# The opening of a one-core transformer decoder layer: the first batch's split queries and keys stored and loaded group by group from two queues, constants and buffer clearing moved later, twenty-eight unused products at the start, and new instruction tables

## Chip, cores and metric

The kernel runs on one core of a Trainium2 chip. The metric is device time in microseconds (us) for one execution; a run's number is the median of several executions. A profile is one more execution, taken by the hardware profiler. A core has five engines with an instruction queue each: TensorE (PE, matrix products), VectorE (DVE), ScalarE (ACT), GpSimd (POOL) and SyncE (SP, which here only starts transfers), and sixteen DMA engines that move the bytes.

## What is computed

One decoder layer with norms after each part, on x of 4 batches x 512 tokens x 128 features:

```
x = layernorm(x + self_attention(x))       # 16 heads of 8, ALiBi slopes, causal mask, softmax
x = layernorm(x + cross_attention(x, ctx)) # 16 heads, keys and values from 77 context tokens
x = layernorm(x + moe(x))                  # gate, softmax, 2 of 8 experts, 256 places an expert
```

Of the self attention: `qkv = x @ W_qkv.T`, `scores = q @ k.T * 8**-0.5 - slope * (key - query)`, masked above the diagonal, softmax, times v, times `W_o.T`. The experts are two products (128 to 512 to 128) with a GELU between, weighted and summed by token.

## The kernel before

**Order.** All work is cut into small events, and a table `ORDER` lists for each of the five engines the events that it runs, in order. The number behind an `@` in PE's list is the PSUM home that the event fills: 0 to 2 are three slots of 128 x 1024 fp32, 3 is the small bank `p_misc`. An event that fills a home waits until the event that filled it before has been emptied. Everything an engine does stands in its row's order, so an event that waits holds up all that stand behind it on its engine. Events carry their batch b (0 to 3) and, in attention, their group g (0 to 3, four heads each) and a fill f.

**Self attention, event by event.** `qk.b` on PE makes queries and keys of a batch in fp32. ACT rounds them to bf16 (the high part), and DVE's `qk2.b` makes the middle and low parts in three instructions. A score product then needs 48 rows per head (8 features x 6 products of parts), so the parts are stored to DRAM by `qst.b` on SP (six DMAs: three runs of rows for queries, three for keys, `store_runs`) and read back stacked by `ld.g.b` (four DMAs a group) into `stack_q`, `stack_k`; batches alternate between two buffers of these. `su.g.b.f` on PE makes the scores of a group in five fills for the row maxima, and DVE's `su` reduces each fill. POOL's `ss.g.b` splits the maxima into parts, PE's `sm.g.b` turns them, ACT copies them out and SP's `smx.g.b` writes them as three more rows into the stack. `se.g.b.f` on PE makes the scores again, turned and with the maximum subtracted, ACT takes the exponential, POOL's `mk` masks, and `sv.g.b.*` multiplies by the values (`vp.b`), with sums that are divided out in `so.g.b`. Then `sot`, `sop`, `snm` are output projection and norm. Cross attention has the same events with x for s (`xst`, `xld`, `xu`, `xm`, `xe`, `xv`, `xo`, `xop`, `xnm`); `ckv`, `ck2`, `cst`, `cld` prepare its keys and values once. `xlg`, `pk`, `xct`, `pl` route tokens, and `snd.b.n` on POOL sends 128 tokens each to the experts' slots.

**The opening.** SP starts the loads of weights and of all four batches of x, then `CONSTS` (cross weights, context, masks, bias), then `later` (eight constants for later parts and the constant rows of the second buffers), `tok.0`, `tok.1`, and only then `qst.0`. POOL's six `clr` events fill the experts' slots and the result rows in DRAM with fixed values (3.1 MB in all) as soon as `later` has landed, ahead of all else on POOL. `ld.0.0` waits for all six stores of batch 0 (`parts_out0`). ACT's copy for batch 1 (`qk.1`) waits for the same, since the buffer of parts is single.

**The end.** After attention the routing of batch 3 ends the chain, its sends follow on POOL, and eight experts run one after another.

Of the kernel before, what the change touches and what calls it, by code (L numbers as in the profile page):

```python
# [15 lines left out]
P = 128  # L16
B, S, D = 4, 512, 128
H, HD = 16, 8
# [1209 lines left out]
```

## Time and profile before

| | |
|---|---|
| median of 3 runs | 390.79 us (390.74 to 391.1) |
| the profiled execution | 391.31 us |
| its span, from first to last instruction | 389.6 us |
| mean granted TensorE clock | 0.788 of full speed |
| busy: PE, DVE, ACT, POOL | 265.2, 234.3, 174.1, 152.8 us |
| moved by DMA | 40.93 MB, 105 GB/s over the span |

Times in the rows are counted from the start of the span; what lies around the span is 391.31 - 389.6 = 1.7 us. The profiled execution is 0.5 us longer than the median. Busy times are sums over the whole span; what bounds a stretch is read from the stretch. A share of 1 in "DMA share" means that all sixteen engines moved packets all the time.

### The profile page before, as it was taken

The page shows a single profiled execution, that of the slowest core. Times are in us where ns is not written, and L with a number is a line of the kernel's source. Part 1 is how long each engine was busy: PE and PEld are TensorE (multiplying, and loading weights), DVE is VectorE, ACT ScalarE, POOL GpSimd, SP SyncE. Part 2 cuts the span into 40 slices and gives each one's busy share as a digit, 9 for nine tenths or more (in the row PEclk, how much of TensorE's full clock was granted, in tenths as well). Part 3 has the DMA queues.
Part 4 walks back from the last instruction along what each step waited for, and adds up shares of the span by engine and source line. Part 5 has one row for each costly group of instructions (what it writes and reads, how often), then busy time and mean ns, then how long its engine had stood idle before and what let it go on. Part 6 is the DMA issues. An engine that isn't in the chain of part 4 may idle for free.

```text
span 389.6 us, 7345 instructions
## 1 busy us (share of the span) xinstructions
PE 265.2 (68%) x2586; PEld 140.8 (36%) x2586; DVE 234.3 (60%) x595; ACT 174.1 (45%) x262; POOL 152.8 (39%) x298
## 2 busy tenths in 40 slices
PE   5700678898798998969897989875873301999100
PEld 3400423343334543334344334442332201899100
DVE  1402976967889988694888766668347420132173
ACT  2201037766456667826676667642450000634015
POOL 1320024334334455242237467222723542045374
PEclk9665559999798999985999599975585555899755
DMA  6697942205255430461041161221100103311252
GB/s 144 171 328 253 266 110 69 53 3 191 82 165 186 143 111 18 165 206 58 11 131 56 37 205 41 103 70 30 44 23 14 41 18 107 114 41 35 75 192 90
DMA packets 38001, 40.93 MB, mean 105 GB/s; under 512 B 7027, under 2 KB 30676, under 8 KB 37930
## 3 DMA queue, kind: packets, MB, share of 16 engines
q1 hardware_dynamic: 35566, 34.86, 30.2%
q0 software_dynamic: 2400, 5.60, 4.4%
q8 instruction: 22, 0.36, 0.4%
q14 instruction: 13, 0.11, 0.1%
HBM read 22.44 MB, written 18.35 MB: 105 GB/s over the span
## 4 chain that ended last, share of the span: by engine, by line
PE 39%; DVE 27%; issue 13%; ACT 6%; DMA 5%; POOL 4%; SPq 4%; POOLq 0%; ACTq 0%; DVEq 0%
PE p_slot L525 16%; PE p_out L525 10%; PE p_misc L525 6%; DVE negmax_s L973 3%; ACT probs L760 3%; DVE negmax_s L975 2%; POOL slots_d L1133 2%; PE p_misc L638 2%; DMA bv_row<-in_bv 1%; DVE negmax_s L978 1%; DVE negmax_x L984 1%; DVE x L842 1%; SPq L442 1%; PE p_misc L645 1%; DVE negmax_s L976 1%
## 5 line engine op out<-in xcount | busy, mean ns | idle before, releaser
L760 ACT ACTIVATE probs<-p_slot 128x1024 f32<-128x1024 f32 x80 | 79.7, 1026 | 27.3 <-PE p_slot L525 26.4
L1097 POOL TENSOR_SCALAR_AFFINE_SELECT probs<-probs 128x512 f32<-128x512 f32 (+1 forms) x80 | 45.5, 572 | 54.6 <-ACT probs L760 54.0
L525 PE MATMUL p_slot<-stack_k,stack_q 51*128 51x512 bf16 (+3 forms) x256 | 37.9, 333 | 27.4 <-issue 22.0
L525 PE MATMUL p_out<-probs,v_s 128*9 128x256 f32 (+3 forms) x512 | 47.9, 472 | 1.0 <-ACT probs L760 0.4
L1133 POOL DMA_INDIRECT slots_d<-pay,slot x32 | 31.7, 989 | 32.8 <-DVE slot L936 18.2
L973 DVE TENSOR_REDUCE negmax_s<-p_slot 128x2 f32<-128x1024 f32 x32 | 38.7, 1220 | 7.6 <-PE p_slot L525 7.5
L767 ACT ACTIVATE probs_x<-p_slot 77x1024 f32<-77x1024 f32 x32 | 32.0, 1019 | 17.5 <-PE p_slot L525 17.3
L525 PE MATMUL p_slot<-stack_q,stack_k 54*128 54x512 bf16 (+3 forms) x256 | 34.4, 331 | 6.9 <-ACT probs L760 2.3
L975 DVE TENSOR_REDUCE negmax_s<-p_slot 128x2 f32<-128x768 f32 x32 | 30.5, 954 | 6.5 <-PE p_slot L525 6.0
L525 PEld LDWEIGHTS p_slot<-stack_k,stack_q 51*128 51x128 bf16 x256 | 13.5, 98 | 47.7 <-issue 34.3
L984 DVE TENSOR_REDUCE negmax_x<-p_slot 128x8 f32<-128x616 f32 x32 | 24.9, 792 | 5.5 <-PE p_slot L525 5.4
L775 ACT COPY u_sb<-p_out 128x512 f32<-128x512 f32 x32 | 18.7, 584 | 20.8 <-PE p_out L525 20.7
L525 PEld LDWEIGHTS p_slot<-causal_half,ident_half 64*128 64x128 bf16 x512 | 24.4, 103 | 9.3 <-issue 3.4
L525 PE MATMUL p_slot<-causal_half,ident_half 64*128 64x64 bf16 x512 | 27.0, 200 | 0.0
L1140 POOL DMA_INDIRECT y_d<-probs,yrow x16 | 15.5, 971 | 25.9 <-issue 17.2
L1080 POOL CAST nm_parts_s<-negmax_s 128x16 bf16<-128x16 f32 x16 | 3.1, 196 | 55.5 <-DVE negmax_s L978 55.5
L525 PE MATMUL p_out<-probs_x,v_x 77*9 77x512 f32 x128 | 20.4, 716 | 1.8 <-ACT probs_x L767 1.7
L638 PE MATMUL p_misc<-ident,u_sb 128*128 128x128 f32 x112 | 19.2, 296 | 3.5 <-ACT u_sb L775 2.0
L978 DVE TENSOR_REDUCE negmax_s<-p_slot 128x4 f32<-128x1024 f32 x16 | 19.5, 1220 | 2.7 <-PE p_slot L525 2.5
L525 PEld LDWEIGHTS p_slot<-stack_q,stack_k 54*128 54x128 bf16 x256 | 9.0, 97 | 31.7 <-issue 11.3
L950 DVE TENSOR_TENSOR qk<-p_slot,qk_parts 128x1024 f32<-128x1024 f32 x4 | 4.9, 1220 | 25.2 <-ACT qk_parts L738 25.2
L809 ACT ACTIVATE probs<-p_slot,b 128x256 f32<-128x256 f32 x32 | 12.9, 474 | 12.3 <-PE p_slot L525 12.3
(185 smaller groups left out, 466.2 us busy)
## 6 DMA issues: line engine op xcount, KB each, us to landing
stack_q<-q_stack_d SPq DMA_DIRECT2D x32, 96.0 KB, 2.6
stack_k<-k_stack_d SPq DMA_DIRECT2D x32, 96.0 KB, 2.7
y_d<-zeros POOLq DMA_DIRECT2D x4, 512.0 KB, 11.0
stack_q<-in_w SPq DMA_DIRECT2D x8, 256.0 KB, 2.7
stack_k<-in_w SPq DMA_DIRECT2D x8, 256.0 KB, 3.0
probs_x<-y_d SPq DMA_DIRECT2D x8, 256.0 KB, 4.6
q_stack_d<-qk_parts SPq DMA_DIRECT2D x4, 384.0 KB, 4.2
k_stack_d<-qk_parts SPq DMA_DIRECT2D x4, 384.0 KB, 4.6
```

What stands on the lines that cost most here:

```text
L525: return nc.tensor.matmul(dst, lhs, rhs, start=start, stop=stop)
L638: last = nc.tensor.transpose(bank(ev)[:, t * P:(t + 1) * P], u_of(k, g, b)[:, t * P:(t + 1) * P], ident[:])
L760: nc.scalar.activation(probs["s"][:, n % 2, f], pair(ev)[:], ACT.Exp).then_inc(emptying(ev), 1)
L767: nc.scalar.activation(probs["x"][0:C, n % 2, f], pair(ev)[0:C], ACT.Exp).then_inc(emptying(ev), 1)
L775: nc.scalar.copy(u_of(k, g, b), p_out[:]).then_inc(out_taken, 1)
L973: last = nc.vector.tensor_reduce(nm[:, :, f, 3], pair(ev)[:], X_AXIS, ALU.max, negate=True)
L975: nc.vector.tensor_reduce(nm[:, :, f - 2, 2], pair(ev)[:, :, 0:3 * P], X_AXIS, ALU.max, negate=True)
L978: last = nc.vector.tensor_reduce(nm[:, :, :, 1], pair(ev)[:].rearrange("p u (j c) -> p u j c", j=2), X_AXIS, ALU.max, negate=True)
L984: nc.vector.tensor_reduce(nm[:, :, f, :], pair(ev)[:, :, 0:NT * C].rearrange("p u (t c) -> p u t c", c=C), X_AXIS, ALU.max, negate=True).t ...
L1097: g_.affine_select(out=view, in_=view, compare_op=ALU.is_ge, fill=0.0, base=0, pattern=pattern, channel_multiplier=-1).then_inc(masked, 1)
L1133: g_.indirect_dma_start(slots_d, bass.IndirectOffsetOnAxis(ap=slot[:, i, choice, t:t + 1], axis=0), pay[:, i, choice, t, :], None, bounds_ ...
L1140: g_.indirect_dma_start(y_d, bass.IndirectOffsetOnAxis(ap=yrow[:, e, t:t + 1], axis=0), ys[:, e, t, :], None, bounds_check=2 * B * S - 1, ...
```

## The change

The parts of batch 0 are handled in two halves (queries, then keys) and four groups. PE signals after the query product alone (`first_q`); ACT rounds queries and keys in two instructions; DVE splits them in two times three. New events `st0.g` and `ld0.g` store and load one group, the queries on SP and the keys on ACT, each with semaphores of its own; they replace `qst.0` and `ld.g.0`. A `CONSTS` list is cut in two: masks and identity go ahead as `MASK_CONSTS`, which is what `su` now waits for. The loads of x for batches 2 and 3 (`xin`), the constant rows of the second buffers (`rows`) and `later` move behind the loads of batch 0, and the six clears stand between later events on POOL. PE begins with 28 products of a tile of ones into `p_misc` that nothing reads. The five tables are new from end to end.

```
-            for b in range(B):
+            for b in range(2):
                 sp.dma_start(x_t[:, b * S:(b + 1) * S], a["x_t"][:, b * S:(b + 1) * S]).then_inc(xt_in[b], 16)
                 if b == 0:
...
+                    for dst, src in MASK_CONSTS:
+                        sp.dma_start(dst, src).then_inc(masks_in, 16)
+                    constant_rows(sp, 0)
             for dst, src in CONSTS:
                 sp.dma_start(dst, src).then_inc(consts_in, 16)
...
+        def store_first(queue, which, g):
+
+            rows = (q_d, k_d)[which][0, G * g:G * g + G].rearrange("h (d n) s -> (h d) n s", n=PRODUCTS)
+            parts = qk_parts[G * HD * g:G * HD * (g + 1), :, which, :]
+            for k, (first, many) in enumerate(RUNS):
+                src = parts[:, 0:many, :] if which == 0 else parts[:, k, :].unsqueeze(1).broadcast_to([G * HD, many, S])
+                queue.dma_start(rows[:, first:first + many, :], src).then_inc(first_out[which][g], 16)
+
+        def load_first(queue, which, g):
+
+            queue.wait_ge(first_out[which][g], 16 * len(RUNS))
+            for u in range(2):
+                queue.dma_start(*stack_rows((sq, sk)[which][0], (q_d, k_d)[which][0], u, 2 * g, 2 * g + 2)).then_inc(stack_in["s"][0][g], 16)
...
+                if kind == "st0":
+                    if ev[1] == 0:
+                        sp.wait_ge(qk_split, 2)
+                    store_first(sp, 0, ev[1])
+                if kind == "ld0":
+                    load_first(sp, 0, ev[1])
...
+            pe.wait_ge(zeros_set, 1)
+            for _ in range(WARM):
+                mm(p_misc[:, 0:P], ones[:], ones[:])
             pe.wait_ge(w_in, 16)
...
-                    pe.wait_ge(consts_in, 16 * len(CONSTS))
+                    pe.wait_ge(masks_in, 16 * len(MASK_CONSTS))
...
+                if kind == "st0":
+                    if ev[1] == 0:
+                        act.wait_ge(qk_split, 4)
+                    store_first(act, 1, ev[1])
+                if kind == "ld0":
+                    load_first(act, 1, ev[1])
...
+                    if b == 0:
+                        for w in range(2):
+                            dve.wait_ge(qk_high, w + 1)
+                            last = nc.vector.tensor_tensor(qk[:, w], pair(src)[:, w], qk_parts[:, 0, w], ALU.subtract)
+                            last.then_inc(qk_rest if w == 0 else emptying(src), 1)
```

Two lines of the tables, of POOL before and after:

```
-        clr.0 clr.1 clr.2 clr.3 clr.4 clr.5 ss.0.0 ss.1.0 mk.0.0.0 mk.0.0.1 mk.0.0.2 mk.0.0.3 mk.0.0.4 ss.2.0 mk.1.0.0
+        ss.0.0 ss.1.0 mk.0.0.0 ss.2.0 mk.0.0.1 clr.0 mk.0.0.2 mk.0.0.3 mk.0.0.4 mk.1.0.0 mk.1.0.1 ss.3.0 clr.1
```

**SP, around the first store of batch 0.** Before, the stores of whole batches (`q_stack_d`, `k_stack_d`) stand behind the token loads, and the first load of a stack behind all of them and the store of the cross keys (`xk_stack_d`):

```order
L469 DMA x_tok<-in_x 128x4x128 x2
L413 DMA q_stack_d<-qk_parts 128x3x512 [waits qk_split]
L413 DMA q_stack_d<-qk_parts 128x2x512
L413 DMA q_stack_d<-qk_parts 128x512
L413 DMA k_stack_d<-qk_parts 128x3x512
L413 DMA k_stack_d<-qk_parts 128x2x512
L413 DMA k_stack_d<-qk_parts 128x512
L413 DMA xk_stack_d<-xk_parts 128x3x308 [waits ctx_split]
L413 DMA xk_stack_d<-xk_parts 128x2x308
L413 DMA xk_stack_d<-xk_parts 128x308
L442 DMA stack_q<-q_stack_d 48x2x512 [waits parts_out0]
L442 DMA stack_k<-k_stack_d 48x2x512
```

In the changed kernel SP's queue reads at the same place as follows. The stores, of 32 rows for one group, follow the last of `CONSTS`, and the first load stands behind two of the four groups:

```order
L450 DMA bv_row<-in_bv 128x128
L425 DMA q_stack_d<-qk_parts 32x3x512 [waits qk_split]
L425 DMA q_stack_d<-qk_parts 32x2x512
L425 DMA q_stack_d<-qk_parts 32x512
L425 DMA q_stack_d<-qk_parts 32x3x512
L425 DMA q_stack_d<-qk_parts 32x2x512
L425 DMA q_stack_d<-qk_parts 32x512
L431 DMA stack_q<-q_stack_d 48x2x512 [waits first_out00]
L431 DMA stack_q<-q_stack_d 48x2x512
L417 DMA xk_stack_d<-xk_parts 128x3x308 [waits ctx_split]
```

The token loads and `later` are gone from ahead of the stores, and the store of the cross keys now stands between the first and the second group's load.

**ACT, the same work for the keys, in the changed kernel.** Before, ACT issued no transfer at all. The rows ahead of the first store scale the cross weights and wait for `CONSTS`:

```order
L800 COPY v_s<-p_misc 128x64x8 [waits small_ready,psum_filled3] x2
L803 ACTIVATE bq_s<-b_col 128x1 [waits consts_in]
L804 ACTIVATE wx_q<-wx 128x128
L425 DMA k_stack_d<-qk_parts 32x3x512 [waits qk_split]
L425 DMA k_stack_d<-qk_parts 32x2x512
L425 DMA k_stack_d<-qk_parts 32x512
L807 ACTIVATE xk_parts<-p_slot,b_col 128x308 [waits psum_filled1]
L425 DMA k_stack_d<-qk_parts 32x3x512
L425 DMA k_stack_d<-qk_parts 32x2x512
L425 DMA k_stack_d<-qk_parts 32x512
L431 DMA stack_k<-k_stack_d 48x2x512 [waits first_out10]
L431 DMA stack_k<-k_stack_d 48x2x512
```

The key stores of group 0 stand behind the wait for `CONSTS`, and those of group 1 behind the rounding of the cross keys (`xk_parts`).

**PE, around the first exponential of batch 0.** `stack_k,stack_q` are score fills for the maxima (`su`), `stack_q,stack_k` those for the exponentials (`se`). Before, the first `se` stand behind eleven `su`, and `qk.1` ran ahead of all of them:

```order
L525 MATMUL p_slot2<-stack_k0,stack_q0 128x512 x2
L525 MATMUL p_slot2<-causal_half,ident_half 128x64 x4
L525 MATMUL p_slot1<-stack_q0,stack_k0 128x512 x2
L525 MATMUL p_slot0<-stack_q0,stack_k0 128x512 x2
L525 MATMUL p_slot1<-stack_k0,stack_q0 128x512 x2
```

In the changed kernel:

```order
L557 MATMUL p_slot1<-stack_k0,stack_q0 128x256 x2
L557 MATMUL p_slot1<-causal_half,ident_half 128x64 x4
L557 MATMUL p_slot2<-stack_q0,stack_k0 128x512 x2
L557 MATMUL p_slot0<-stack_q0,stack_k0 128x512 x2
L557 MATMUL p_slot2<-x_t,w_q 128x512
L557 MATMUL p_slot2<-x_t,w_qkv 128x512
L557 MATMUL p_slot1<-stack_q0,stack_k0 128x128 x2
L557 MATMUL p_slot1<-stack_q0,stack_k0 128x384 x2
L557 MATMUL p_slot0<-stack_k0,stack_q0 128x512 x2
```

The first two `se` now stand behind fifteen `su`, `qk.1` (the two products from `x_t`) follows them, and `su.3.0.0` (last row) stands behind `qk.1`.

## Rows read from the trace of the kernel before

**Rows 1.** The page: PE's busy tenths in forty slices of the span.

```profile
PE   5700678898798998969897989875873301999100
```

**Rows 2.** The chain of work that ended last, 0 to 60: start, us, what.

```profile
7.82 5.79 DMA bv_row<-in_bv
...
13.65 6.33 PE p_slot L525 x14
19.98 19.88 issue
39.85 0.73 PE p_slot L525 x6
```

**Rows 3.** Timeline 15 to 36, SP's and POOL's DMA issues: start, us, engine, line, tile.

```profile
16.11 2.06 POOL L1106 DMA_DIRECT2D slots_d<-empty  x2 [13.60 <-DMA empty<-in_c_empty]
...
16.88 2.62 SPq L413 DMA_DIRECT2D q_stack_d<-qk_parts  x3
...
18.15 3.66 POOL L1106 DMA_DIRECT2D y_d<-zeros  x4
...
24.40 6.93 SPq L413 DMA_DIRECT2D xk_stack_d<-xk_parts  x3
35.56 0.34 SPq L442 DMA_DIRECT2D stack_q<-q_stack_d  x1
```

**Rows 4.** DMA, 15 to 40: queues, then issues with count, size, us to landing.

```profile
q0 software_dynamic: 864, 3.16, 37.2%
...
k_stack_d<-qk_parts SPq DMA_DIRECT2D x1, 384.0 KB, 13.4
```

**Rows 5.** DMA, 40 to 60: one store of batch 1, in the same columns.

```profile
k_stack_d<-qk_parts SPq DMA_DIRECT2D x1, 384.0 KB, 5.8
```

**Rows 6.** Busy us by engine in two stretches, then granted clock, DMA share, GB/s.

```profile
20.00:30.00 10.00, 0.00 (x0) 0.00 (x0) 0.00 (x0) 0.00 (x0) 1.81 (x3) 0.65 1.04 335
...
40.00:50.00 10.00, 7.33 (x97) 4.30 (x93) 9.39 (x12) 0.26 (x1) 0.83 (x4) 0.50 1.08 257
```

**Rows 7.** Timeline of PE, 4 to 20: value, context and batch 1 products.

```profile
10.27 1.16 PE L525 MATMUL p_slot<-w_qkv,x_t 128*128 128x128 f32 x8 [0.43 <-DMA x_t<-in_x_t]
...
14.84 1.92 PE L525 MATMUL p_slot<-wx,ctx_t 128*77 128x128 f32 x8
16.55 1.92 PE L525 MATMUL p_slot<-x_t,w_q 128*128 128x512 f32 x2
```

**Rows 8.** Timeline of ACT and DVE, 13 to 52.

```profile
13.74 0.29 ACT L750 ACTIVATE wx_q<-wx 128x128 f32<-128x128 f32 x1
...
16.79 0.52 ACT L753 ACTIVATE xk_parts<-p_slot,b_col 128x308 bf16<-128x308 f32 x1 [2.76 <-PE p_slot L525]
...
36.66 1.22 DVE L950 TENSOR_TENSOR qk<-p_slot,qk_parts 128x1024 f32<-128x1024 f32 x1 [17.45 <-ACT qk_parts L738]
...
38.65 1.23 DVE L954 TENSOR_TENSOR qk_parts<-qk,qk_parts 128x1024 bf16<-128x1024 f32 x1
...
51.06 1.22 DVE L978 TENSOR_REDUCE negmax_s<-p_slot 128x4 f32<-128x1024 f32 x1
```

**Rows 9.** Timeline of SP's queue, 39 to 44.

```profile
39.34 0.43 SPq L442 DMA_DIRECT2D stack_q<-q_stack_d  x1
...
41.98 1.81 SPq L413 DMA_DIRECT2D k_stack_d<-qk_parts  x3
```

**Rows 10.** The tile q_stack_d, 0 to 60: all its stores and loads.

```profile
DMA to landing us min/median/max: 2.3/5.2/14.2
```

**Rows 11.** Timeline: the first exponentials, and the first fill of batch 1.

```profile
52.91 1.94 ACT L760 ACTIVATE probs<-p_slot 128x1024 f32<-128x1024 f32 x2 [4.58 <-PE p_slot L525]
...
69.90 0.39 PE L525 MATMUL p_slot<-stack_k,stack_q 51*128 51x512 bf16 x2 [0.17 <-DVE negmax_s L976]
```

**Rows 12.** Timeline 297 to 302: the last norm before the routing of batch 3.

```profile
297.56 0.69 DVE L1007 TENSOR_TENSOR r_x<-p_misc,x_bias 128x512 f32<-128x512 f32 x1 [0.86 <-PE p_misc L525]
...
301.04 1.13 DVE L842 TENSOR_SCALAR pay<-r_x,mv_x,rstd_x 128x128 f32<-128x128 f32 x4 [1.27 <-POOL rstd_x L1110]
```

More of the change, by code:

```diff
@@ L141 @@
[L141 to L147 removed]
+        qk.0@0 vp.0@3 vp.1@3 ckv@1 su.0.0.0@2 su.0.0.1@0 su.0.0.2@1 su.0.0.3@2 su.0.0.4@0 su.1.0.0@1 su.1.0.1@2
@@ new lines @@
+    "SP": """
+        st0.0 st0.1 ld0.0 cst st0.2 ld0.1 cld st0.3 ld0.2 ld0.3 smx.0.0 xin.2 xin.3 rows later smx.1.0 tok.0 smx.2.0
+        tok.1 qst.1 ld.0.1 smx.3.0 ld.1.1 ld.2.1 ld.3.1 smx.0.1 smx.1.1 smx.2.1 qst.2 tok.2 ld.0.2 ld.1.2 xst.0
+        smx.3.1 ld.2.2 xld.0.0 qst.3 ld.3.2 xld.1.0 ld.0.3 smx.0.2 xld.2.0 ld.1.3 xld.3.0 smx.1.2 ld.2.3 ld.3.3
+        smx.2.2 tok.3 xst.1 smx.3.2 xld.0.1 xld.1.1 smx.0.3 xld.2.1 we.0 xmx.0.0 xld.3.1 we.1 xmx.1.0 we.2 we.3
+        xmx.2.0 xmx.3.0 xst.2 smx.1.3 xld.0.2 xld.1.2 smx.2.3 xld.2.2 xld.3.2 smx.3.3 x2s.0 xmx.0.1 we.4 xmx.1.1 we.5
+        we.6 we.7 xmx.2.1 xmx.3.1 xmx.0.2 xst.3 xmx.1.2 xld.0.3 xmx.2.2 xld.1.3 xmx.3.2 xld.2.3 xld.3.3 x2s.1 xmx.0.3
+        xmx.1.3 xmx.2.3 xmx.3.3 x2s.2 x2s.3""",
@@ L297, in decoder @@
         p_misc = ctx.enter_context(nc.psum_tensor("p_misc", [P, S], F32))
-        w_in, consts_in, rows_in = sem("w_in"), sem("consts_in"), [sem(f"rows_in{i}") for i in range(2)]
+        w_in, consts_in, masks_in, rows_in = sem("w_in"), sem("consts_in"), sem("masks_in"), [sem(f"rows_in{i}") for i in range(2)]
         later_in = sem("later_in")
@@ L308, in decoder @@
         psum_emptied = [sem(f"psum_emptied{i}") for i in range(HOMES)]
-        qk_high, qk_split = sem("qk_high"), sem("qk_split")
+        qk_high, qk_rest, qk_split = sem("qk_high"), sem("qk_rest"), sem("qk_split")
+        first_q = sem("first_q")
+        first_out = [[sem(f"first_out{w}{g}") for g in range(NG)] for w in range(2)]
         parts_out = [sem(f"parts_out{b}") for b in range(B)]
@@ L413, in store_runs, with constant_rows @@
                 queue.dma_start(rows[:, first:first + many, :], src).then_inc(done, 16)
+        def store_first(queue, which, g):
[8 more added lines that the diff above has]
+                queue.dma_start(*stack_rows((sq, sk)[which][0], (q_d, k_d)[which][0], u, 2 * g, 2 * g + 2)).then_inc(stack_in["s"][0][g], 16)
+        def constant_rows(queue, i):
+            for u in range(2):
+                queue.dma_start(half(sq[i], u, NR + 3)[NR:], a["c_ones"][:, 0:NJ]).then_inc(rows_in[i], 16)
+                queue.dma_start(half(sk[i], u, NR + 3)[NR:], a["c_alibi"][u]).then_inc(rows_in[i], 16)
+                queue.dma_start(half(sk[i], u, NR + 6)[NR + 3:], a["c_ones"][:, 0:NJ]).then_inc(rows_in[i], 16)
         @block.sync
@@ L429, in _ @@
                 kind = ev[0]
+                if kind == "st0":
[4 more added lines that the diff above has]
+                    load_first(sp, 0, ev[1])
+                if kind == "xin":
+                    b = ev[1]
+                    sp.dma_start(x_t[:, b * S:(b + 1) * S], a["x_t"][:, b * S:(b + 1) * S]).then_inc(xt_in[b], 16)
                 if kind == "qst":
                     b = ev[1]
-                    sp.wait_ge(qk_split, 2 * order.nth["DVE", ("qk2", b)])
+                    sp.wait_ge(qk_split, 4 + 2 * b)
                     for which in range(2):
@@ L538, in _ @@
                     xb = x_t[:, b * S:(b + 1) * S]
-                    mm(pair(ev)[:, 0, :], w_q[:], xb)
+                    first = mm(pair(ev)[:, 0, :], w_q[:], xb)
+                    if b == 0:
+                        first.then_inc(first_q, 1)
                     mm(pair(ev)[:, 1, :], w_qkv[:, 1, :], xb).then_inc(filling(ev), 1)
```

215 lines of the change are left out of this document (111 added, 104 removed).

## Prediction

> **What bounds the kernel now.** I read the page's slices first: one slice is 9.7 us, and PE's third and fourth digits are 0 (19.5 to 39 us); from the sixth on they are mostly 8 and 9 until the routing near the end [rows 1]. The chain of waits names the hole. It follows PE until 19.98 us and then has 19.88 us of "issue" until the first score fill, `su.0.0.0`, at 39.85 [rows 2]. "Issue" here only means that the chain saw no releaser on an engine; the timeline of the queues shows who it was. SP reaches the first store of batch 0 only at 16.88, the issue of the stores drags to 31.3, and SP starts the first stack load at 35.56 [rows 3]. Between 16.1 and 21.8 POOL issued its six clears. In 15 to 40 us the software queue (POOL's) took 37.2% of the engines and a store of 384 KB took 13.4 us to land; a store of the same size for batch 1 took 5.8 [rows 4, 5]. In the ten us from 20 the DMA engines were full (share 1.04) while PE, DVE and ACT did nothing [rows 6]. So the opening is bound by stores that wait for their turn in the queue and then share the engines with 3.1 MB of clearing that nobody needs until the first sends.
>
> **Step 1, the constants.** In the new kernel the key stores of group 0 stand on ACT behind the scaling that waits for `CONSTS`. Their last, `bv_row`, landed at 13.61 [rows 2]. Two loads of x (512 KB) no longer stand ahead of it; at the 335 GB/s of [rows 6] that is 1.5 us, so 12.1. It can't come before the x of batch 1, which is ahead of it and landed at about 10.3 [rows 7]; the other bound is no gain, 13.6.
>
> **Step 2, the first group.** Scaling takes 0.5 us (0.29 is the longer of two [rows 8]): 12.6. An issue takes 0.43 and a gap of 0.04 on SP [rows 9]; ACT has issued nothing in this trace, so between 0.47 and POOL's 1.03 (2.06 for two [rows 3]). I take 0.47, since both are plain issues of the same form as SP's. Three stores: 14.0. Next on ACT stands the rounding of the cross keys. PE's context products took from 13.65 to 16.76, 3.1 us [rows 2, 7], so they end at 15.2; rounding 0.5 [rows 8], 15.7; three stores of group 1, 17.1; two loads of group 0, 18.1. Its stores must have landed: 2.3 is the shortest of that tile [rows 10], so 16.3, no wait. The loads land 2.3 later, at 20.4. The median landing of 5.2 instead, for stores and loads, gives 25; issues of 1.03 give 25 too. I take 2.3, since that is what a store meets when the engines are not full, and both the clears and the token loads are gone from here. The queries on SP are earlier: they don't wait for `CONSTS`. So `su.0.0.0` at 20.4 instead of 39.85, **19.4 us earlier** (14.9 to 20).
>
> The finer split on DVE (six instructions instead of three) and the early query product lie ahead of the wait for `CONSTS` and cost nothing. The 28 unused products must end before x lands at 4.6. At 0.2 us for a product of 512 columns (half of 0.39 [rows 11]) they take 1.4 us, at half the clock 2.8, from about 1.1; nothing then. If each took the 0.24 of an fp32 pass of 128 columns at half clock (1.92 for eight [rows 7]), 6.7, they would push the split of the keys past `CONSTS` and cost 3.4. I take 0.
>
> **Step 3, to the first exponential.** The granted clock in 40 to 50 was 0.50, the lower level of 1.2 GHz, and DVE was busy 9.4 of 10 us [rows 6]: DVE's maxima set the pace, not PE. Ten fills took 11.7 us (from about 40.6 to 52.28 [rows 2, 8]). The first `se` used to stand behind eleven fills; now it stands behind fifteen, and its slot comes free with the thirteenth reduction. 20.4 + 0.7 for the first fill (0.73 [rows 2]) + 15.2 for thirteen + the same 0.7 for the `se` fill is 37.0, where it was 52.91 [rows 11]. Here 3.5 us of the gain are given back.
>
> **Step 4, batch 1.** Before, the parts of batch 1 were split while SP loaded group 0, at no cost (DVE 36.66 to 39.88 [rows 8]). Now `qk.1` stands behind the second `se` on PE, and `qk2.1` behind `su.3.0.0` on DVE. The second `se` has its slot after one more reduction, 37.5, and ends at 38.2; `qk.1` took 3.4 us at the lower clock (16.55 to 19.98 [rows 2, 7]), 41.6; the third `se` and the fill of `su.3.0.0` 0.7 each, 43.0; its reduction 1.2, 44.2; `qk2.1` 3.2: 47.4. Six stores then go out on SP. Before, their issue ended at 43.79, 3.9 us after the split; the last one began about 0.5 before that and, at 5.8, landed at 49.1 [rows 5, 9], 9.2 after the split: 56.6. Four loads 1.9, landing 2.3: **`su.0.1.0` at 60.8**, where it was 69.90 [rows 11].
>
> Does PE wait for it? Before, from the first exponential to `su.0.1.0` were 17.0 us. Adding the 3.4 of `qk.1` to 37.0 + 17.0 gives 57.4. So PE stands some 3 us at that fill; `sv.1.0.2` and all later `se` are queued behind it, and ACT and DVE wait for those. The gain left is 9.1 us.
>
> **Step 5, the rest.** From `su.0.1.0` to the end of the span were 389.6 - 69.9 = 319.7 us. The work is the same in another order. In the old order `xop.3` on DVE stood behind the slot computation of batch 2: it waited 0.86 for PE, and the norm another 1.27 for POOL's root [rows 12]. In the new one `xop.3` comes first, the root stands ahead of `snd.2.0`, and the slot computation covers it: at most 2.1 gained, at worst nothing, since `xo.3.3` now stands ahead of `pk.2.0` on DVE; I take 1.5. The six clears cost POOL 1.03 each between masks, up to 6 us if nothing covered them, but POOL is busy 153 of 390 us; I take 0.5. Other shifts of the order I can't price; the rest of the table I give plus or minus 3.
>
> Sum: 60.8 + 319.7 - 1.5 + 0.5 = 379.5 of span, plus 1.7 around it 381.2, less 0.5 by which the profiled execution exceeds the median: **380.7 us**.
>
> **A rule that bears on this.** With clears beside them the stores of [rows 4] took 13.4 us, without 5.8. The Trainium skill, DMA: Bandwidth & Descriptors, section "Issuing engines are not separate DMA queues", says that transfers issued by several engines run on the same sixteen DMA engines and interleave, so a second queue saves only the time of issuing. The trace agrees: with POOL's queue beside SP's the share was full and the store slow. By that rule ACT's queue brings no bandwidth, and the clears can hurt wherever they are put; that is the second rival below, whose price comes from the rows.
>
> **The rivals.** *The whole head start carries through.* If batch 1 arrives before PE asks (the clock rises early, or its stores land in 2.3, which gives 57.3), and the extra fills ahead of the first exponential cost nothing because that work is merely done sooner, the gain is 19.4 and the table's 1: about 370.5. For it: DVE has room later (busy 234 of 390). Against it: PE is at 9 tenths afterwards [rows 1], and every step above shows a give-back with a price.
>
> *The clears meet batch 1's stores.* The clears wait for `later`, which SP reaches only behind the rows of `smx.0.0` (about 31) and ten more issues; with its own eight, at 0.43 each, that is 39 and its landing. So they go out from about 42 on, between masks, through the stores and loads of batch 1. A landing of 13.4 instead of 5.8 [rows 4, 5] moves `su.0.1.0` to 68.4: 388. Against it: the clears are spread, one per group of masks, not six in a row.
>
> *Slower.* The same clash, with the loads of batch 1 hit as well. At the longest landing of that tile, 14.2 us [rows 10], in place of 2.3, on top of the stores' 13.4, the fill comes at 80.3 and the time is 400. It turns slower from the point where `su.0.1.0` comes after 70.9, that is, where the loads take more than 4.8 us beside slow stores. It needs all engines full from 48 to 70, some 7 MB at 335 GB/s, while by their shapes stores, loads, tokens and all the clears come to 4.9 (0.8, 0.8, 0.3, 3.1).
>
> **Chances.** The forecast (376 to 385) 0.55; whole head start (368 to 376) 0.22; clears meet the stores (385 to 390) 0.18; slower 0.05. The range 371 to 388 leaves out a little of each end. A difference of 0.2% (0.8 us) is about what a measurement of this kernel can tell from none: faster by more 0.92, within it 0.03, slower 0.05.
>
> **What would show it.** The first score fill near 20 (step 2), with ACT's first store near 12.6 (step 1); the first exponential near 37; the second stretch of `x_t,w_q` products near 38 at 1.9 us for two passes; the first fill from the second stack buffers near 60.8, with PE idle for some 3 us ahead of it, released by a stack load. Landing times of batch 1's stores near 5.8 speak for the forecast, above 10 for the clears. It would be wrong if ACT's issues took 1 us, if the constants landed no earlier, or if the end, from the first fill of batch 1 on, differed from 319.7 by more than 4.

## The result, and the profile after

The changed kernel took 373.12 us in the median of four executions (367.33, 370.68, 375.57, 378.82), the kernel before 390.95; the ratio is 0.941 (95%: 0.933 to 0.949). The four stand exactly in the order of their mean granted clock (0.821, 0.807, 0.794, 0.781), and a ratio in this document leaves out executions more than 1.5% above the shortest, so this one compares 367.33 and 370.68 with before. The profile below is of the longest one, span 377.1 us. First two rows of its page, PE's busy tenths as in [rows 1] and the granted clock, in slices of 9.4 us:

```profile
PE   8457866897979998689989969999972203999000
...
PEclk9955896998799999886999975555685555999655
```

PE's hole in the third and fourth slices is closed; the four slices in a row at half clock (226 to 264 us) come back below. The chain of waits (start, us, what), as [rows 2]:

```profile
12.70 0.23 ACTq L425
...
13.18 2.22 DMA k_stack_d<-qk_parts
...
15.76 2.20 DMA stack_k<-k_stack_d
...
18.00 0.73 PE p_slot L557 x5
...
22.33 2.80 issue
...
36.47 5.08 PE p_slot L557 x15
...
52.37 0.94 POOL slots_d L1172
...
55.66 3.82 issue
59.48 0.72 PE p_slot L557 x6
```

The 19.88 us of "issue" of [rows 2] are gone: one group of keys is stored (13.18) and loaded (15.76) in 2.2 us each, and `su.0.0.0` stands at 18.00. Two waits took the hole's place: 2.80 us for group 1 and 3.82 for batch 1, whose first fill is at 59.48. Next the timelines of ACT, DVE and PE in the opening, as [rows 8, 11]:

```profile
12.24 0.59 ACT L800 COPY v_s<-p_misc 128x512 f32<-128x512 f32 x1 [1.25 <-PE p_misc L557]
12.25 0.90 ACTq L425 DMA_DIRECT2D k_stack_d<-qk_parts  x2
...
35.92 1.02 ACT L814 ACTIVATE probs<-p_slot 128x1024 f32<-128x1024 f32 x1 [2.33 <-PE p_slot L557]
```

```profile
41.58 1.23 DVE L1039 TENSOR_REDUCE negmax_s<-p_slot 128x2 f32<-128x1024 f32 x1 [4.03 <-PE p_slot L557]
...
44.79 1.54 DVE L1020 TENSOR_TENSOR qk_parts<-qk,qk_parts 128x1024 bf16<-128x1024 f32 x1
...
60.23 1.23 DVE L1039 TENSOR_REDUCE negmax_s<-p_slot 128x2 f32<-128x1024 f32 x1 [8.76 <-PE p_slot L557]
...
283.86 0.69 DVE L1073 TENSOR_TENSOR r_x<-p_misc,x_bias 128x512 f32<-128x512 f32 x1
...
289.21 1.11 DVE L896 TENSOR_SCALAR pay<-r_x,mv_x,rstd_x 128x128 f32<-128x128 f32 x4
```

```profile
37.01 2.07 PE L557 MATMUL p_slot<-x_t,w_q 128*128 128x512 f32 x2
38.87 1.91 PE L557 MATMUL p_slot<-x_t,w_qkv 128*128 128x512 f32 x2
```

The 4.03 us of DVE are `qk.1`'s products in front of `su.3.0.0`; the 8.76 are the wait for batch 1 as DVE sees it. The two rows after 283 answer to [rows 12]: neither has a wait now. The store that took 13.4 and 5.8 us [rows 4, 5] takes 3.6 for batch 1 (DMA, 45 to 62):

```profile
slots_d<-empty POOLq DMA_DIRECT2D x1, 520.0 KB, 6.1
...
k_stack_d<-qk_parts SPq DMA_DIRECT2D x1, 384.0 KB, 3.6
```

Last, a stretch that holds that of [rows 6] and three of the middle (length, busy us of PE, PEld, DVE, ACT, POOL, granted clock, DMA share, GB/s):

```profile
20.00:40.00 20.00, 13.57 (x130) 7.02 (x130) 16.31 (x20) 2.56 (x4) 3.25 (x14) 0.50 0.69 158
...
185.00:217.00 32.00, 29.96 (x366) 13.97 (x358) 24.01 (x80) 24.94 (x34) 17.85 (x40) 1.00 0.32 104
217.00:223.00 6.00, 2.83 (x42) 1.73 (x42) 5.62 (x21) 1.54 (x3) 4.79 (x8) 0.91 0.12 36
223.00:270.00 47.00, 46.05 (x264) 20.49 (x263) 25.73 (x87) 23.41 (x36) 13.24 (x38) 0.50 0.15 48
```

From 20 to 40 us DVE works 16.31 of 20 us. From 217 to 223 PE is busy 2.83 of 6 us, mostly waiting for DVE; then its clock is at the lower level, 1.2 GHz, until about 270, and PE is busy nearly all of this time (46.05 of 47 us) while DVE and ACT idle half of it. This stretch is bound by PE's clock, as the next run shows. The kernel before has a stretch at this clock too:

```profile
258.00:270.00 12.00, 7.84 (x62) 3.79 (x63) 9.61 (x46) 3.24 (x7) 1.68 (x9) 0.52 0.16 44
270.00:285.00 15.00, 13.89 (x70) 6.48 (x70) 6.23 (x22) 7.36 (x12) 11.10 (x18) 0.50 0.15 48
```

Nothing of it was in the prediction.

### The profile page after: what moved, and what is told of

It is laid out like the page before. It is cut to its first block, busy times and chain, and to the rows that moved or that the text cites. A ratio compares the mean times of both kernels' runs of the same rounds, so it can differ in the third digit from the quotient of the medians.

```text
span 377.1 us, 7426 instructions
## 1 busy us (share of the span) xinstructions
PE 274.1 (73%) x2614; PEld 146.3 (39%) x2614; DVE 233.1 (62%) x598; ACT 175.2 (46%) x263; POOL 152.5 (40%) x298
## 4 chain that ended last, share of the span: by engine, by line
PE 45%; DVE 31%; issue 9%; POOL 5%; DMA 5%; ACT 3%; ACTq 0%; SPq 0%; POOLq 0%; DVEq 0%
PE p_slot L557 18%; PE p_out L557 12%; PE p_misc L557 8%; DVE negmax_s L1039 5%; DVE negmax_s L1041 4%; DVE negmax_s L1044 3%; POOL slots_d L1199 2%; PE p_misc L676 2%; DVE negmax_s L1042 2%; PE p_misc L683 1%; PE p_misc L695 1%; DMA x_t<-in_x_t 1%; DVE fin_stats L1120 1%; ACT probs_x L821 1%; DVE qk L1016 1%
## 5 line engine op out<-in xcount | busy, mean ns | idle before, releaser
L557 PE MATMUL p_slot<-stack_k,stack_q 51*128 51x512 bf16 (+3 forms) x256 | 39.5, 343 | 17.5 <-issue 6.9
L557 PE MATMUL p_out<-probs,v_s 128*9 128x256 f32 (+3 forms) x512 | 44.7, 444 | 1.4 <-POOL probs L1163 1.0
L557 PE MATMUL p_slot<-stack_q,stack_k 54*128 54x512 bf16 (+3 forms) x256 | 32.2, 312 | 7.8 <-DVE negmax_s L1042 2.5
L821 ACT ACTIVATE probs_x<-p_slot 77x1024 f32<-77x1024 f32 x32 | 32.1, 1019 | 12.1 <-PE p_slot L557 12.0
L557 PEld LDWEIGHTS p_slot<-causal_half,ident_half 64*128 64x128 bf16 x512 | 25.3, 106 | 10.7 <-issue 4.6
L557 PE MATMUL p_slot<-causal_half,ident_half 64*128 64x64 bf16 x512 | 28.1, 205 | 0.0
L557 PE MATMUL p_out<-probs_x,v_x 77*9 77x512 f32 x128 | 23.5, 817 | 1.5 <-ACT probs_x L821 1.5
L676 PE MATMUL p_misc<-ident,u_sb 128*128 128x128 f32 x104 | 20.0, 324 | 2.0 <-ACT u_sb L829 1.5
L863 ACT ACTIVATE probs<-p_slot,b 128x256 f32<-128x256 f32 x32 | 12.9, 474 | 12.1 <-PE p_slot L557 12.1
L729 PE MATMUL p_slot<-ident,probs 128*128 128x128 f32 x16 | 3.4, 311 | 18.5 <-DMA probs<-slots_d 18.5
```

The source lines that it names most:

```text
L557: return nc.tensor.matmul(dst, lhs, rhs, start=start, stop=stop)
L676: last = nc.tensor.transpose(bank(ev)[:, t * P:(t + 1) * P], u_of(k, g, b)[:, t * P:(t + 1) * P], ident[:])
L821: nc.scalar.activation(probs["x"][0:C, n % 2, f], pair(ev)[0:C], ACT.Exp).then_inc(emptying(ev), 1)
```

## Experiments

Each run is given by the median and range of its executions. The median of the kernel before in the same session was 390.98 (`after_again`, `fill_gap`, `one_queue`, `no_warm`), 391.12 (`fill_elsewhere`, `clears_late_only`, `clears_early`, `batch1_early`), 391.50 (`old_rest`, `batch1_mid`, `fill_more`, `before_filled`) or 392.56 (the two corners of the square and `all_steps`).

**The clock.** The changed kernel again, unedited (`after_again`).

> The changed kernel once more, nothing edited. Clock theory (what my sum lacks comes from TensorE's granted clock, which falls to 0.50 from 222 to 268 us in the one profile and need not in other executions): the times spread again over 366 to 380 us and order with the mean granted clock (0.78 to 0.82); in a profile with a mean clock above 0.80 the first fill of batch 1 still comes at 59.5 give or take 1, and the stretch of 225 to 270 us is granted more than 0.75 and is some 8 us shorter. Rival, the order (the new table saves more in the rest than I gave it): in a profile of about 368 us the clock of 225 to 270 is again near 0.5, and the saving stands in DVE's or POOL's idle time after 285 us.

372.71 us (363.01 to 379.94): clocks 0.832 for the shortest, 0.772 for the longest. The profile is of the shortest, span 361.3:

```profile
185.00:217.00 32.00, 28.34 (x356) 13.66 (x356) 25.25 (x90) 23.11 (x32) 19.03 (x43) 1.00 0.30 96
217.00:223.00 6.00, 4.47 (x21) 1.74 (x21) 4.03 (x8) 3.02 (x5) 4.47 (x11) 0.72 0.11 35
220.00:223.00 3.00, 3.00 (x14) 0.99 (x14) 1.23 (x2) 1.74 (x3) 1.90 (x6) 0.52 0.07 22
223.00:247.00 24.00, 21.34 (x219) 10.06 (x221) 17.56 (x54) 17.79 (x29) 9.26 (x25) 1.00 0.27 86
223.00:270.00 47.00, 38.48 (x316) 19.68 (x314) 33.75 (x139) 28.04 (x44) 19.73 (x40) 0.86 0.19 60
```

Its first fill of batch 1 is at 58.87, 0.6 us ahead of the first profile's; the last routing product (`x2_t` by `w_gate`) stands at 276.08 instead of 292.32, and behind it both need the same 85 us. The 16 us between the two executions lie between these points. The transposes behind the idle place (`sxt.3`) tell how they are spread. Their rows in the first and in the second profile (timeline of PE):

```profile
222.78 1.08 PE L695 MATMUL p_misc<-ident,x 128*128 128x128 f32 x4 [1.02 <-DVE x L896]
```

```profile
219.17 0.81 PE L695 MATMUL p_misc<-ident,x 128*128 128x128 f32 x4 [1.00 <-DVE x L896]
```

From there to the last routing product one execution needs 69.5 us and the other 56.9, which is 12.6 of the 16. The clock falls at this place in both. It is back at 223 us in the short execution and at about 270 in the long one.

Is the idle place at 217 to 223 what goes ahead of the fall? `fill_gap` gives PE work there that changes no result:

```diff
+        REPEAT = {("xu", 0, 2, 0): 2, ("xu", 0, 2, 1): 5, ("xu", 1, 2, 0): 3, ("xu", 1, 2, 1): 3}
...
-                    for t in range(NT):
+                    for t in [t for _ in range(REPEAT.get(ev, 1)) for t in range(NT)]:
...
+                    for _ in range(12 if b == 3 else 0):
+                        mm(bank(ev)[:, 0:P], ones[:], ones[:])
```

> Repeats four cross-attention score fills of batch 2 (9 extra repeats of 0.31 us) and sends 12 unused products ahead of the transposes of the last x1, all on PE between 217 and 223 us, where PE was busy 2.84 of 6 us in the profile; results are the same. Clock theory, with the idle stretch as what goes ahead of the fall: the clock is not 0.50 from 222 to 268 us, the median falls to 366 to 370 and the executions lie closer together than those of the changed kernel. Rival (the fall has nothing to do with that idle stretch): the clock falls near 222 us as before, the times spread over 366 to 380, and the extra products cost 0 to 2 us.

364.19 us (359.65 to 366.07), ratio to before 0.9285 (0.9228 to 0.9341); clocks 0.831 to 0.851:

```profile
217.00:223.00 6.00, 4.86 (x127) 3.54 (x119) 5.64 (x21) 1.45 (x3) 4.82 (x8) 1.00 0.13 39
223.00:270.00 47.00, 36.17 (x329) 17.76 (x328) 34.98 (x142) 29.62 (x46) 21.58 (x46) 1.00 0.20 61
```

The clock holds, the spread falls from 17 to 6 us, and the median by 8.5. The shortest executions differ by less (363.01 and 359.65), and the ratios, 0.9342 (0.9265 to 0.9419) without the filling, overlap: what the filling takes away is above all the long executions. The counter-check `fill_elsewhere` does as much extra work earlier:

```diff
-        REPEAT = {("xu", 0, 2, 0): 2, ("xu", 0, 2, 1): 5, ("xu", 1, 2, 0): 3, ("xu", 1, 2, 1): 3}
+        REPEAT = {("xu", 0, 0, 0): 2, ("xu", 0, 0, 1): 5, ("xu", 1, 0, 0): 3, ("xu", 1, 0, 1): 3}
...
-                    for _ in range(12 if b == 3 else 0):
+                    for _ in range(12 if b == 1 else 0):
```

> The same 9 extra repeats and 12 unused products as in the kernel with the filled gap, but in batch 0's cross-attention fills and ahead of the transposes of the second x1, that is, before the idle stretch of 217 to 223 us and not in it; results are the same. If it is filling that stretch that kept the clock up: the times spread over 364 to 380 again and order with the clock, median near 373. Rival (any extra products do it, or the chance of the executions): median at 364 to 367, spread as small as with the filled gap.

370.24 us (365.37 to 375.21), clocks 0.801 to 0.832. This lies between the unedited kernel and `fill_gap`. In its profile, of the shortest execution, the clock falls at the old place (0.84 and 0.86 where `fill_gap` has 1.00):

```profile
217.00:223.00 6.00, 3.40 (x34) 2.01 (x35) 5.22 (x14) 2.49 (x4) 4.75 (x9) 0.84 0.12 37
223.00:270.00 47.00, 39.92 (x318) 19.60 (x317) 32.70 (x130) 28.52 (x45) 20.57 (x44) 0.86 0.19 61
```

So it does matter which place is filled. All five profiles of this order without the filling (the two above, `fill_elsewhere`, `one_queue`, `no_warm`) have the fall between 219 and 224 us; the four that add this filling alone, or to other openings (`fill_gap`, `clears_early`, `batch1_early`, `batch1_mid`), have 1.00 from 205 to 229. That extra products elsewhere are worth nothing is not shown by six executions.

**Opening or order?** The run `old_rest` put before's order behind the new opening from group 1 on, with batch 1's products ahead (in PE's order `ckv@1 qk.1@2 su.0.0.0@0`).

> The change's code with its opening (stored and loaded by group, two queues, clears and late constants behind, batch 1's products ahead of the first fill as in the run on batch 1), but from group 1 of batch 0 on the order on all engines is that of the kernel before; no filled gap. Splits my sum between head start and order. If my step 5 holds for the old order (the rest unchanged) and the new order's effect is separate: the last routing product (x2_t, w_gate) stands 9 to 11 us earlier than the 304.17 of before, time 379 to 383. Rival (any shift of the opening lets the clock stay up later, the order has no part in it): last w_gate product before 285, time 366 to 376.

390.99 us (387.28 to 393.72). The first exponential came at 40.40, yet nothing was won. The timeline of POOL shows where it went:

```profile
42.40 0.41 POOL L1165 TENSOR_SCALAR_AFFINE_SELECT probs<-probs 128x256 f32<-128x256 f32 x1 [0.49 <-ACT probs L816]
50.99 1.14 POOL L1174 DMA_DIRECT2D slots_d<-empty  x1 [8.18 <-DMA empty<-in_c_empty]
```

The first clear waits for the late constants, which SP issued late; the masks behind it waited 8.18 us, and PE for them. So this run doesn't separate opening and order. The clean cut (`new_opening_old_rest`) keeps all five new orders up to the first five fills of batch 1, and has before's behind:

```diff
 PE
 ... sv.2.0.0 su.0.1.3@1 se.2.0.4@0 su.0.1.4@2 sv.2.0.1
-su.1.1.0@1 se.3.0.0@0 su.1.1.1@2 sv.2.0.2 sm.0.1@3 ...
+se.3.0.0@2 sv.2.0.2 se.3.0.1@1 se.3.0.2@2 su.1.1.0@0 ...
```

> The changed kernel with its own order up to the first five fills of batch 1 (PE up to sv.2.0.1, ACT to se.2.0.4, DVE to su.0.1.4, POOL to ss.0.1, SP to ld.3.1; some 65 us), and from there the order of the kernel before on every engine. One corner of a square (opening old or new, rest old or new) of which the kernel before and the changed kernel are two others. If my step 5 holds for the old order: first fill of batch 1 near 59.5, the last routing product 9 to 11 us ahead of before's 304.17, time 379 to 383 with little spread; then the rest of the gain is the new order's (and its clock's). Rival (the opening alone makes the whole gain): 366 to 377. Other rival, after the first attempt with the old order: the head start is swallowed by waits that the old order has elsewhere: 387 to 391.

382.37 us (379.54 to 386.39), ratio 0.9771 (0.9716 to 0.9826). The opposite corner:

> The opposite corner: the kernel before up to the same cut (one queue, batch 0 stored whole, clears and constants early), and from there the new order on every engine. If opening and order add up: before less the order's part, 372 to 384, with a spread of some 10 us and a granted clock in 270 to 285 us that differs between executions. Rival (the new order is worth nothing by itself): 389 to 392, first routing and last routing product where they were.

379.81 us (371.08 to 387.05), clocks 0.781 to 0.837. The last routing product, first in the one and then in the other profile (timeline of PE; 304.17 before):

```profile
292.32 1.85 PE L559 MATMUL p_misc<-w_gate,x_t 128*128 128x8 f32 x8 [0.77 <-ACT x_t L844]
```

```profile
284.50 1.85 PE L528 MATMUL p_misc<-w_gate,x_t 128*128 128x8 f32 x8 [0.77 <-ACT x_t L791]
```

The opening alone is worth 10.2 us, with a range of 7 us; the order alone is worth 12.7, with a range of 16. Together they were worth 17.8 and 18.3 in the two sessions of the changed kernel, so in medians the square closes only to within 5 us. By pairs of nearly equal mean clock the order is worth 5.6 with the old opening (392.64 at 0.780, 387.05 at 0.781) and 8.5 with the new one (383.25 at 0.788, 374.80 at 0.792). Straight lines of time by clock, fitted to all executions of each corner, give 6.7 and 8.3 at 0.79; both are estimates. The rest goes with the clock, as far as these estimates tell.

**The opening's parts.** Clears alone, on the kernel before:

```diff
 POOL
-clr.0 clr.1 clr.2 clr.3 clr.4 clr.5 ss.0.0 ss.1.0 mk.0.0.0 mk.0.0.1 mk.0.0.2 ...
+ss.0.0 ss.1.0 mk.0.0.0 mk.0.0.1 clr.0 mk.0.0.2 ...
```

> One part alone, on the kernel before: the six clears stand among POOL's masks, at the places that the change gives them; all else is as before (one queue, batch 0 stored whole, late constants early). If the clears were what held batch 0's stores: these land in about 5 us instead of 13.4, the first fill comes near 30 (split done 16.6, plus 9.2 from split to last landing as batch 1's stores had it, plus 1.9 and 2.3) instead of 39.85, and the time is 380 to 384. Rival (grouping and the second queue made the gain, the clears only shared what was free): first fill after 37, time 388 to 391.

385.08 us (381.06 to 390.05), ratio 0.9836 (0.9796 to 0.9875). The stores (DMA, 14 to 34) and the first fill (PE):

```profile
k_stack_d<-qk_parts SPq DMA_DIRECT2D x2, 384.0 KB, 5.1
```

```profile
30.04 0.61 PE L525 MATMUL p_slot<-stack_k,stack_q 51*128 51x512 bf16 x2 [11.63 <-issue]
```

The landing took 5.1 instead of 13.4, and the first fill came at 30.04 instead of 39.85, as expected; the time fell by 6 us and stayed 1 us above the top of what I gave. The other 4 us of the opening (groups, second queue, later constants and x) were not taken apart further than in the runs that follow. Clears and late constants early again, on `fill_gap` (`later` first on SP, `clr.0` to `clr.5` first on POOL):

> One part undone, on the kernel with the filled gap (364.2 us): the late constants go first on SP again and the six clears first on POOL, while batch 0 is still stored and loaded by group on two queues. If the clears set the opening: stores of batch 0 land in 5 us and more instead of 2, the first fill comes at 24 to 30 instead of 18, and the time is 5 to 12 us more, 369 to 376. Rival (small stores by group pass beside the clears): first fill before 21, time within 2 us of 364.

371.81 us (366.86 to 374.38), 7.6 more. The first fill I had wrong: it comes at 20.38, the small stores of group 0 slip through. Group 1 pays (timeline of PE):

```profile
32.67 0.61 PE L558 MATMUL p_slot<-stack_k,stack_q 51*128 51x512 bf16 x2 [8.30 <-issue]
```

The first exponential is at 43.47 instead of 34.54. One queue for both halves:

```diff
 SP
+                    for which in range(2):
+                        if ev[1] == 0:
+                            sp.wait_ge(qk_split, 2 + 2 * which)
+                        store_first(sp, which, ev[1])
```

> The keys' stores and loads of batch 0 go out on SP behind the queries' of the same group, so that one queue issues all 40 (at 0.43 us each) instead of 20 on SP and 20 on ACT. If a second queue saves issuing alone: group 0 is there at 17 to 19 us as before (18.0), group 1 some 3 us later than 25.1, group 3 near 29; the time rises by 1 to 3 us. Rival (the second queue brings bandwidth): stores take well above 4 us to land and the first fill comes after 21. Other rival: no difference, since DVE's maxima set the pace of these fills; first exponential within 0.5 us of 35.9.

372.84 us (370.95 to 377.57). First fill 18.20, group 1 at 26.16 instead of 25.12, first exponential 37.04, first fill of batch 1 62.18: 1 to 3 us later in the profile. The median is level with the changed kernel's, but its clocks lie high (0.795 to 0.813), and at equal clock it is 2 to 5 us longer (377.57 at 0.795 against 375.57 at 0.794; 370.95 and 372.38 at 0.813 against 367.34 at 0.814). And without the unused products (`WARM = 0`):

> The 28 unused products at the start are gone. My step gave them nothing. If right: the first exponential within 1 us of 35.9 and the time unchanged. Rival (they lift the granted clock for the context products, which took 0.68 and 1.04 us per pair and four against 1.40 and 1.92 before): those take the longer times again, ACT rounds the cross keys some 1.5 us later, the second group's keys follow that much later, and the time rises by 1 to 2 us.

374.07 us (366.95 to 380.89), first exponential 35.14: no difference.

**Further than the change.** Batch 1's parts ahead of the first fill, on `fill_gap`:

```diff
 PE
-ckv@1 su.0.0.0@2 su.0.0.1@0 su.0.0.2@1 su.0.0.3@2 su.0.0.4@0 su.1.0.0@1 ...
+ckv@1 qk.1@2 su.0.0.0@0 su.0.0.1@1 su.0.0.2@0 su.0.0.3@1 su.0.0.4@0 su.1.0.0@1 ...
 DVE
+su.0.0.4 qk2.1 su.1.0.0 ...
```

> On the kernel with the filled gap: batch 1's query and key products, split and stores stand ahead of batch 0's first fill (PE), behind ACT's last load of batch 0, behind group 0's maxima (DVE), and behind the last load of batch 0 (SP). My step 4 says that the wait for batch 1 and the 4 us in which PE and DVE make its parts cost the head start. If right: no idle stretch of PE at the first fill of batch 1, which comes near 52 instead of 59.5, and the time is 4 to 7 us below 364, 357 to 360. Rival (the work is only moved ahead: first exponential later by the same 4 us, or DVE is the bound from there on): first fill of batch 1 after 56, time within 2 us of 364.

365.32 us (363.62 to 366.54): the rival's. The first exponential came at 41.43 and the first fill of batch 1 at 62.19. DVE stood for ACT, which waited for SP's last stores:

```profile
28.27 1.23 DVE L1020 TENSOR_TENSOR qk<-p_slot,qk_parts 128x1024 f32<-128x1024 f32 x1 [4.91 <-ACT qk_parts L790]
```

With those stores earlier (`st0.2 ld0.1 st0.3 ld0.2 ld0.3 cst qst.1 cld` on SP):

> As the run with batch 1 early, on the kernel with the filled gap, but SP issues the last query stores of batch 0 before the cross keys' stores and loads, so that ACT's rounding for batch 1, which waits for them, comes near 24 us instead of 27.2 and DVE's split does not stand idle for 4.9 us ahead of it. If my step 4 is right and the early placement failed by that wait alone: first exponential at 37 to 39 instead of 41.4, time 359 to 363. Rival (the work is only moved): first exponential after 40, or the time within 1.5 us of 364.

362.73 us (360.80 to 364.18), first exponential 39.11: between the two. The ratio, 0.927 (0.9225 to 0.9316), does not tell it from `fill_gap`'s. PE's next wait is for masks behind the first clear, which waited 4.56 us for the late constants:

```profile
49.01 1.89 PE L559 MATMUL p_out<-probs,v_s 128*9 128x128 f32 x16 [2.48 <-POOL probs L1167]
```

More filling, on `fill_gap`: unused products into a bank ahead of its fill, or into `p_out` while it is free.

```diff
+        AT_HOME = {('su', 0, 1, 0): 36, ('xe', 0, 0, 0): 28, ('sxt', 0): 4, ('xm', 3, 0): 4}
+        AFTER = {('so', 0, 1): 8, ('su', 3, 1, 3): 14, ('xo', 0, 0): 4, ('xe', 1, 0, 1): 4, ('xm', 3, 0): 12}
...
+                for _ in range(AFTER.get(last_ev, 0)):
+                    mm(p_out[:, 0:P], ones[:], ones[:])
...
+                for _ in range(AT_HOME.get(ev, 0)):
+                    mm(bank(ev)[:, 0:P], ones[:], ones[:])
```

> The kernel with the filled gap, and 110 more unused products in the four other idle places of PE that go ahead of a fall: 36 ahead of the first fill of batch 1 (55 to 59 us), 26 around 90 to 93, 28 ahead of the first cross-attention exponential's fill (154 to 157), 24 around 167 to 170; results are the same. Clock theory: the granted clock stays at 1.00 at 59 to 65, 92 to 98, 157 to 163 and 170 to 178 us, and the time falls from 364 to 355 to 361. Rival (in these stretches DVE's maxima, not PE, set the pace): the clock stays up but the time is within 2 us of 364; or the extra products delay fills: 365 to 368.

359.18 us (356.85 to 360.23):

```profile
60.00:100.00 40.00, 35.22 (x444) 17.75 (x448) 35.38 (x58) 24.43 (x31) 18.84 (x39) 1.00 0.52 159
150.00:185.00 35.00, 32.30 (x423) 17.64 (x423) 28.87 (x54) 21.57 (x30) 9.42 (x31) 1.00 0.41 128
```

The clock is full where `fill_gap` had 0.86 and 0.80, and the time is 5 us less (ratio 0.9186, 0.9139 to 0.9234). The products are 114; the expectation's 110 is a slip. The same means on the kernel before (`before_filled`: `xxt.0`, `xxt.1`, `xo.0.2`, `xo.1.2` and three places in `p_out`):

> The kernel before with 12 unused products ahead of two routing transposes, 16 ahead of two output transposes (xo) of batch 2 and 38 in p_out while it is free, all in PE's idle places of 212, 251 to 257 and 263 to 270 us, ahead of the long stretch at a granted clock of 0.50 (258 to 287); results are the same. If idle places go ahead of the fall of the clock in any kernel: the stretch of 225 to 270 is granted 0.95 and more, that of 270 to 285 well above 0.50, and the time falls by 4 to 10 us, to 381 to 387. Rival (that fall belongs to the routing's dependences, DVE is the bound there): clock as before or higher, time within 2 us of 391.

389.52 us (384.22 to 400.33). In the profile, an execution of 391.18 us, the clock holds longer and then is lost anyway:

```profile
223.00:270.00 47.00, 39.03 (x407) 20.23 (x403) 31.96 (x116) 25.90 (x40) 18.77 (x42) 0.94 0.25 79
270.00:285.00 15.00, 14.02 (x64) 5.38 (x58) 5.06 (x19) 7.44 (x11) 9.63 (x14) 0.50 0.14 43
285.00:310.00 25.00, 12.25 (x54) 8.40 (x50) 14.13 (x76) 3.72 (x7) 9.49 (x10) 0.50 0.08 22
```

Filling moved the fall and did not avoid it. The mean clock rose (0.809 on average, before 0.786) and the time hardly fell, so a higher mean clock alone is no gain. Everything that helped, in one kernel (the clears some 15 masks later too, by the table, not the expectation's 25, and `later` behind `smx.1.0`):

> What the runs so far point to, in one kernel: filled idle places of PE (as in the run with four more of them, less the one ahead of batch 1's first fill), batch 1's products ahead of the first fill with SP's early query stores, the late constants behind the maxima of the second group on SP, and the six clears some 25 masks later on POOL, since the mask that waited behind the first clear held PE for 2.5 us at 46.5 to 49.0 in the run with batch 1's parts at 24 us. If the three add up: 354 to 358. Rival (batch 1's early parts and the clears are hidden by the first stall of PE further on): 358 to 361, as the run with more filling.

356.78 us (352.77 to 357.89), ratio 0.908 (0.9025 to 0.9135): the best of the study, 16 us below the changed kernel.

## Why the prediction failed where it did

**Step 1, right by luck.** ACT's first store stands at 12.25 (12.6 foretold), but the wait in front of it was another. `bv_row` was issued at 6.88 and needed 3.5 us to land (the tile's DMA row below; 5.8 before), so `CONSTS` were there at 10.4 and not at 12.1:

```profile
DMA to landing us min/median/max: 3.5/3.5/3.5
```

ACT came to the store late since it waited 1.25 us for PE's value product of batch 1, which the step does not have. In `after_again`, where that product was done earlier and `bv_row` needed 3.9, the first store stands at 10.79.

**Step 2, held.** The first fill came at 18.00 (20.4 foretold): the context products ran at the upper clock and took 0.68 and 1.04 instead of 1.40 and 1.92, and the stores landed in 2.2. ACT's issues took 0.45, near SP's price. The unused products cost nothing, and bought nothing (`no_warm`). That the clears held the stores is shown from both sides: moved alone they are worth 6 us, and put back, with the late constants, they cost 7.6.

**The rule on queues, held.** With one queue the 96 KB stores landed in 2.3 and 1.9 us, with two in 3.8 and 2.8; the second queue brought issue time for the later groups and no bandwidth. That is what the Trainium skill says (DMA: Bandwidth & Descriptors, "Issuing engines are not separate DMA queues").

**Step 3, held.** The first exponential came at 35.92 (37.0). The wait of 2.80 for group 1 was missing in the sum; the earlier start paid for it.

**Step 4, held.** `qk.1` ran from 37.01 to 40.78 (38.2 to 41.6), the split was done at 46.33 (47.4), PE waited 3.82 (some 3), and the first fill of batch 1 came at 59.48 (60.8). The first clear went out at 42.40, as the rival of the clears said, but the second only at 52.37, and batch 1's stores landed in 3.2 to 4.0 instead of 5.8, so this rival fell. The clears' price was elsewhere: 0.94 on the chain at 52.37, against the 0.5 of step 5, and masks that stand behind the first clear. The head start is 10.4 us against 9.1. `new_opening_old_rest` is the sum's own case: 10.2 us below before, where the sum has 10.1.

**Step 5, failed.** "The work is the same in another order", the rest 319.7 less 1.5 plus 0.5, that is 318.7, the table give or take 3. In the first profile this even looks right: from 59.48 to the end are 317.6 us. That is luck, since 47 us of them ran at half clock. In the second profile it is 302.4. The tail's term is small and right: from `xop.3`'s sum to the norm, with the slot computation inside, are 5.35 us (283.86 to 289.21) instead of 7.65 (293.39 to 301.04), 2.3 against 1.5. What I mis-sized is the order's term. It measured 7.6 to 12.7 us in the median (17.8 with the opening less 10.2 of the opening alone; 12.7 of the order alone), and I gave it 3 at most. Part of it stands at equal clock (5.6 to 8.5, an argument from pairs of executions), the rest comes with the clock. I had summed durations as if each product had one. The old order has lost its clock at 258 to 285 us in its profile; the new one loses it at 219 to 224 and, in the short executions, soon gets it back. The prediction's own sign, an end that differs from 319.7 by more than 4, points at this step, but I had given it no mechanism and no price.

**The rivals.** 373.12 is near the 370.5 of "the whole head start carries through", but not by it: the head start at batch 1 is 10.4, not 19.4. "Slower" never showed. One sum in the argument against it was wrong: by their rows, stores and loads of batch 1 are 1.6 MB each, not 0.8, so all comes to 6.6 MB and not 4.9, near the 7 that it needs. With issues of 1.03 us step 2 gives 24 and not 25. Neither is in the forecast.

What stays open is why one and the same program gets its clock back within 4 us in some executions and after 47 in others, and which moves of the new order are worth the 5.6 to 8.5.

## What to carry to other kernels

Read the granted clock by stretch before summing durations, and price each product at the clock of the place where it will stand: a stretch where PE is full and the others idle is worth its clock, and here the clock was lost in an idle place of PE just ahead of it. If a few us of PE's waiting go ahead of a long stretch at the lower clock, unused products in a bank that is about to be overwritten are worth a try (126 of them and nine repeats took 13.5 us off here; on the kernel before 78 took 2 off and widened the range). Clearing and late constants belong where no mask or store stands behind them in a queue.

## What the hardware showed unexpectedly

With PE busy 46.05 of 47 us the granted clock stayed at 0.50 from 223 to about 270 us. The Trainium skill (TensorE: Matmul & The Clock Gate, "HAM oscillation — how this bites in real kernels") tells of a kernel in which PE's waits for DMA put it back to the lower clock each time. `fill_gap` agrees for waits for DVE: with PE busy 2.83 of 6 us ahead of it the clock fell, with 4.86 it did not. By the same page ("What's actually happening") a PE that is kept busy gets the upper clock back. In the second profile it did (PE busy 3.00 of 3 us at 0.52, then 1.00 from 223 to 247); in the first, by the profile's busy time, it did not for 47 us, and the measurement decides. An idle place need not bring a fall: in the run with the filled gap PE is busy 1.66 of 3 us from 104 to 107 and the clock stays at 1.00.
